# Second layer of a two-layer attention kernel: five-bank PSUM ring, weight split moved off VectorE, row maximum by difference and relu, denominator wholly on VectorE, value matmuls of two steps together

## The diff under test

- Ring of the last layer: five banks (2, 3, 4, 5, 7) in place of three. Scores keep banks 0 and 1: each `S` makes one 128x512 tile, twice as many steps, and each exponential takes 512 columns in place of 1024.
- Row maximum: for each query tile and pair of key chunks (a, b), `dif` multiplies the query with ka - kb (GpSimd makes `kd` once per head and pair), ScalarE takes the relu of it into SBUF, and one VectorE instruction adds the tile of q kb to it and takes the maximum, since max(a, b) = relu(a - b) + b. Matmuls stay at 64 tiles per head; VectorE takes 32 instructions in place of 64.
- Weight split: ScalarE makes `wh`, GpSimd `wl`, one third at a time.
- Denominator: VectorE adds all 1024 columns; GpSimd's share is gone but for the last sum of each chunk.
- `V` of steps u-3 and u-2 stand together at every odd u.
- Some small tiles are now reused from the first layer's space (left out below).

```diff
--- before.py
+++ after.py
@@ -44,14 +44,15 @@
 NEG = -1e30
 NP0, NP1 = 6, 5
 NS = 2
+NR = 2
+LOW = -3e38
 M1 = NT // 2
 U1 = NC * M1
 ACC = 6
-RING = (4, 5, 7)
+RING0, RING1 = (4, 5, 7), (2, 3, 4, 5, 7)
 MAX0 = (-1.5, 6.0, 21.0, 44.0)
 PROJ1 = (2.05, 20.5)
 STAGE1 = (2.2, 3.0, 3.7)
-SHARE = 704
 MAX1 = 1.6
 
 
@@ -103,10 +104,16 @@
             end = start + step * TPC * (c + 1)
             out += [(end + STAGE1[0], ("hi", h, c)), (end + STAGE1[1], ("lo", h, c))]
             out += [(end + STAGE1[2] + 0.3 * w, ("t", h, c, w)) for w in range(3)]
+            if c % 2:
+                out.append((end + STAGE1[2] + 0.65, ("kd", h, c // 2)))
         for c in range(NC):
             end = u + M1 * c - MAX1
             start = end - M1 if c > 1 else u - MAX1 + 0.4 if c else u - U1 + PROJ1[1] + STAGE1[2] + 0.9
-            items = [("max", h, TPC * c + i, b) for i in range(TPC) for b in range(NC)]
+            pairs = [(h, TPC * c + i, p) for p in range(NC // 2) for i in range(TPC)]
+            items = [("dif", *pairs[0])]
+            for a, b in zip(pairs, pairs[1:] + [None]):
+                items += [("dif", *b)] if b else []
+                items.append(("max", *a))
             out += [(start + (end - start) * k / len(items), item) for k, item in enumerate(items)]
             out += [(end, ("m", h, c)), (end + 1, ("q2", h, c))]
     return sorted(out, key=lambda p: p[0])
...
@@ -180,16 +188,24 @@
...
+        relu = sbuf(ctx, "relu", [P, NR, CH])
+        kd = sbuf(ctx, "kd", [P, NC // 2, CH], F32R)
+        sq2 = sbuf(ctx, "sq2", [P, TPC, D1 + 1])
...
@@ -371,11 +387,13 @@
             return seq
 
         def foreground1(u, half):
+            seq = [("S", 2 * u + half)] if u < U1 * H1 else []
             if half == 0:
-                return [("S", u)] if u < U1 * H1 else []
-            seq = []
+                return seq
             if 0 <= u - 2 < U1 * H1:
-                seq += [("V", u - 2), ("D", u - 2)]
+                if u % 2:
+                    seq += [("V", u - 3), ("V", u - 2)]
+                seq.append(("D", u - 2))
                 if (u - 1) % M1 == 0:
                     seq.append(("O", (u - 1) // M1 - 1))
             if 0 <= u - 4 < U1 * H1 and (u - 3) % M1 == 0:
@@ -409,8 +427,11 @@
         assert [s for s in SEQ0 if s[0] in ("pj", "mix")] == [
             ({"sd": "pj", "sd2": "mix"}[s[0]], s[1]) for s in NORM if s[0] != "sd3"]
         SEQ1 = merge(by_place(preparation1() + after1), U1 * H1 + 16, foreground1)
-        ring0 = Ring(SEQ0, ("max", "F", "pj", "mix", "lin"), ("k", "q", "q2", "at", "lt", "lt2"))
-        ring1 = Ring(SEQ1, ("proj", "max", "F", "y"), ("t", "q2", "zt"))
+        ring0 = Ring(RING0, SEQ0, ("max", "F", "pj", "mix", "lin"), ("k", "q", "q2", "at", "lt", "lt2"))
+        ring1 = Ring(RING1, SEQ1, ("proj", "max", "F", "y"), ("t", "dif", "q2", "zt"))
+        PAIR1 = [step[1:] for step in SEQ1 if step[0] == "dif"]
+        assert PAIR1 == [step[1:] for step in SEQ1 if step[0] == "max"]
+        SLOT1 = {pair: i for i, pair in enumerate(PAIR1)}
 
         def wait_read(eng, ring, step):
 
@@ -520,7 +541,7 @@
             sp.wait_ge(s_res, NC)
             for h in range(H1):
                 if h:
-                    sp.wait_ge(s_wh, h)
+                    sp.wait_ge(s_wh, 3 * h)
                 c0 = h * E1 * D1
                 sp.dma_start(wraw[:, 0, :], A["Wq"][:, c0:c0 + E1 * D1]).then_inc(s_w, 16)
                 for i in range(2):
...
@@ -741,7 +762,7 @@
                 if kind == "proj":
                     _, h, n, j = step
                     bank = take(ring1, step)
-                    pe.wait_ge(s_wh, h + 1)
+                    pe.wait_ge(s_wh, 3 * h + j + 1)
                     pe.wait_ge(s_xl, n // TPC + 1)
                     o, t = ps[:, bank, 0:E1 * D1], slice(P * n, P * (n + 1))
                     pe.matmul(o, xh[:, t], wh[:, j, :], start=True, stop=False)
@@ -752,34 +773,37 @@
                     pe.wait_ge(s_st1, NC * h + c + 1)
                     src = (sk1, sk2, sq1)[w]
                     chunk_transposes(ring1, step, lambda i: src[:, i, :], D1 if w == 1 else P).then_inc(s_turn1, 1)
-                elif kind == "max":
-                    _, h, it, b = step
+                elif kind in ("dif", "max"):
+                    _, h, it, p = step
                     bank = take(ring1, step)
                     wait_read(pe, ring1, ("t", h, NC - 1, 2))
-                    pe.matmul(ps[:, bank, :], q1T[:, h % 2, P * it:P * (it + 1)],
-                              k1T[:, h % 2, CH * b:CH * (b + 1)], start=True, stop=True).then_inc(s_turn1, 1)
+                    if kind == "dif":
+                        pe.wait_ge(s_kd, NC // 2 * h + p + 1)
+                        keys = kd[:, p, :]
+                    else:
+                        keys = k1T[:, h % 2, CH * (2 * p + 1):CH * (2 * p + 2)]
+                    pe.matmul(ps[:, bank, :], q1T[:, h % 2, P * it:P * (it + 1)], keys,
+                              start=True, stop=True).then_inc(s_turn1, 1)
                 elif kind == "q2":
                     _, h, c = step
                     pe.wait_ge(s_m1, NC * h + c + 1)
                     chunk_transposes(ring1, step, lambda i: sq2[:, i, 0:D1 + 1], D1 + 1).then_inc(s_turn1, 1)
                 elif kind == "S":
-                    u = step[1]
+                    s = step[1]
+                    u, i = s // 2, s % 2
                     h, c, m = u // U1, u % U1 // M1, u % M1
-                    if u >= NS:
-                        pe.wait_ge(s_exp1, u - NS + 1)
+                    if s >= NS:
+                        pe.wait_ge(s_exp1, s - NS + 1)
                     wait_read(pe, ring1, ("q2", h, c))
-                    for i in range(2):
-                        b = 2 * (u % NS) + i
-                        t = slice(P * (2 * m + i), P * (2 * m + i + 1))
-                        q = slice(CH * c, CH * (c + 1))
-                        pe.matmul(ps[:, b, :], k1T[:, h % 2, t], q1T[:, h % 2, q], start=True, stop=False)
-                        mm = pe.matmul(ps[:, b, :], k2T[0:D1 + 1, h % 2, t], q2T[0:D1 + 1, h % 2, q],
-                                       start=False, stop=True)
-                    mm.then_inc(s_sc1, 1)
+                    t = slice(P * (2 * m + i), P * (2 * m + i + 1))
+                    q = slice(CH * c, CH * (c + 1))
+                    pe.matmul(ps[:, i, :], k1T[:, h % 2, t], q1T[:, h % 2, q], start=True, stop=False)
+                    pe.matmul(ps[:, i, :], k2T[0:D1 + 1, h % 2, t], q2T[0:D1 + 1, h % 2, q],
+                              start=False, stop=True).then_inc(s_sc1, 1)
                 elif kind == "V":
                     u = step[1]
                     h, c, m = u // U1, u % U1 // M1, u % M1
-                    pe.wait_ge(s_exp1, u + 1)
+                    pe.wait_ge(s_exp1, 2 * u + 2)
                     if m == 0 and h * NC + c:
                         pe.wait_ge(s_oT1, h * NC + c)
                     for i in range(2):
@@ -922,7 +946,14 @@
                                      scale=-1.0).then_inc(s_g2, 1)
             for step in SEQ1:
                 kind = step[0]
-                if kind == "hi":
+                if kind == "w":
+                    h = step[1]
+                    act.wait_ge(s_w, 48 * (h + 1))
+                    for j in range(3):
+                        if h:
+                            wait_turn(act, ring1, ("proj", h - 1, NT - 1, j))
+                        nc.scalar.activation(wh[:, j, :], wraw[:, j, :], ACT.Copy).then_inc(s_whi, 1)
+                elif kind == "hi":
                     _, h, c = step
                     tiles = slice(TPC * c, TPC * (c + 1))
                     wait_experts(act, NT * h + TPC * (c + 1) - 1)
@@ -938,26 +969,32 @@
                     _, h, c, w = step
                     wait_turn(act, ring1, step)
                     if h >= 2:
-                        act.wait_ge(s_sc1, U1 * (h - 1))
+                        act.wait_ge(s_sc1, 2 * U1 * (h - 1))
                     rows, q = slice(0, D1 if w == 1 else P), slice(CH * c, CH * (c + 1))
                     if w == 2:
                         nc.scalar.activation(q2T[0:D1, h % 2, q], ps[0:D1, ring1.bank(step), :], ACT.Copy)
                     nc.scalar.activation((k1T, k2T, q1T)[w][rows, h % 2, q],
                                          ps[rows, ring1.bank(step), :], ACT.Copy).then_inc(s_read1a, 1)
+                elif kind == "dif":
+                    i = SLOT1[step[1:]]
+                    wait_turn(act, ring1, step)
+                    if i >= NR:
+                        wait_read(act, ring1, ("max", *PAIR1[i - NR]))
+                    nc.scalar.activation(relu[:, i % NR, :], ps[:, ring1.bank(step), :],
+                                         ACT.Relu).then_inc(s_read1a, 1)
                 elif kind == "q2":
                     _, h, c = step
                     wait_turn(act, ring1, step)
```

(87 more changed lines are left out.)

## What the kernel has to compute

```python
ss = sigmoid(x @ Ws).reshape(b, t, H, E);  sd = sigmoid(x @ Wd).reshape(b, t, H, E)
ss_g = ss * topk_mask(ss, 3);  md = topk_mask(sd, 3);  sd_g = sd * md
q5 = (x @ Wq).reshape(b, t, H, E, DH)
kv = (x @ Wkv).reshape(b, t, 2, H, E, DH);  k5, v5 = kv[:, :, 0], kv[:, :, 1]
q = einsum('bthed,bthe->bhtd', q5, sd_g)
k = einsum('bthed,bthe->bhtd', k5, ss_g)
v = einsum('bthed,bthe->bhtd', v5, ss_g)
attn = softmax(einsum('bhid,bhjd->bhij', q * DH**-0.5, k), axis=-1)
out = einsum('bhij,bhjd->bihd', attn, v)
o5 = einsum('bthd,dm->bthm', out, Wo).reshape(b, t, H, E, DIM)
x = x + einsum('bthem,bthe->btm', o5, md)
```

## Baseline

| what | value |
|---|---|
| median of 3 runs | 1856.77 us (1856.28 to 1867.85) |
| span of the profiled execution | 1857.2 us |
| busy over the span: PE, DVE, ACT, POOL | 1645.3, 1435.4, 782.5, 878.0 us |
| stretch 940 to 1080 us, busy of 140: PE, DVE, ACT, POOL | 130.18, 118.73, 50.56, 107.55 us |
| stretch 1360 to 1500 us, busy of 140: PE, DVE, ACT, POOL | 130.16, 120.09, 52.32, 108.04 us |
| granted TensorE clock in both stretches (share of full speed) | 0.99 |
| chain that ended last: PE, DVE, issue, POOL, ACT | 66%, 19%, 7%, 5%, 2% |

### One profiled run, no edit

One profiled execution on the slowest core, in us unless ns is written; L12 is line 12 of the kernel. 1 busy time (PEld: TensorE's weight loads), 2 busy tenths in 40 slices (PEclk: granted clock), 3 DMA queues, 4 the chain that ended last, 5 costly groups with the idle time before them and its releaser, 6 DMA issues.

```text
span 1857.2 us, 26270 instructions
## 1 busy us (share of the span) xinstructions
PE 1645.3 (89%) x8612; PEld 999.3 (54%) x8612; DVE 1435.4 (77%) x2387; ACT 782.5 (42%) x1046; POOL 878.0 (47%) x906
## 2 busy tenths in 40 slices
PE   3899999999999672699899899899999899899997
PEld 2555555555554361566466466466565565565554
DVE  4996785785786369888888888888898888988862
ACT  3457557567556320223433434334334234234441
POOL 2710000000000024358678589589588587687654
PEclk9799999999999775889899999999999999999996
DMA  2000000000000000000000000000000000000000
GB/s 58 1 1 1 1 1 1 1 1 1 1 1 1 11 1 11 0 11 1 11 1 2 11 1 1 11 1 1 12 1 1 11 1 1 1 1 1 1 11 13
DMA packets 12224, 9.34 MB, mean 5 GB/s; under 512 B 3840, under 2 KB 11584, under 8 KB 12096
## 3 DMA queue, kind: packets, MB, share of 16 engines
q1 hardware_dynamic: 12096, 7.66, 1.5%
HBM read 6.61 MB, written 1.05 MB: 4 GB/s over the span
## 4 chain that ended last, share of the span: by engine, by line
PE 66%; DVE 19%; issue 7%; POOL 5%; ACT 2%; SPq 0%; DMA 0%; DVEq 0%; POOLq 0%; ACTq 0%
PE ps L786 10%; PE ps L606 8%; PE ps L623 7%; PE ps L638 7%; PE ps L759 6%; PE ps L581 5%; PE ps L775 4%; PE ps L776 4%; DVE den L1283 3%; PE ps L747 3%; DVE mxp L1256 3%; PE ps L749 2%; PE ps L748 2%; POOL z L1398 2%; PE ps L797 2%
## 5 line engine op out<-in xcount | busy, mean ns | idle before, releaser
L960 ACT ACTIVATE pbuf<-ps 128x1024 f32<-128x1024 f32 x256 | 262.1, 1024 | 524.0 <-PE ps L776 520.9
L1074 DVE TENSOR_REDUCE mxp<-ps 128x1 f32<-128x512 f32 (+3 forms) x560 | 354.2, 671 | 112.2 <-PE ps L606 56.2
L1256 DVE TENSOR_REDUCE mxp<-ps 128x1 f32<-128x512 f32 x512 | 342.5, 682 | 66.8 <-PE ps L759 66.1
L875 ACT ACTIVATE pbuf<-ps 128x1024 f32<-128x1024 f32 (+3 forms) x320 | 281.7, 896 | 199.1 <-PE ps L626 98.5
L1283 DVE TENSOR_TENSOR den<-den,pbuf 128x704 f32<-128x704 f32 x224 | 292.0, 1303 | 1.1
L786 PE MATMUL ps<-pbuf,h_v 128*64 128x512 f32 x1024 | 284.4, 634 | 0.0
L759 PE MATMUL ps<-k1T,q1T 128*128 128x512 f32 x512 | 223.4, 453 | 38.7 <-DVE mxp L1256 25.1
L1383 POOL TENSOR_TENSOR den<-den,pbuf 128x320 f32<-128x320 f32 x224 | 235.0, 1049 | 42.1 <-ACT pbuf L960 26.5
L606 PE MATMUL ps<-kM,qT 128*128 128x512 f32 (+3 forms) x640 | 243.6, 427 | 9.5 <-ACT kM L862 4.3
L1238 DVE TENSOR_TENSOR gt<-ps,gate 128x320 f32<-128x320 f32 x384 | 182.6, 484 | 54.8 <-PE ps L749 51.7
L623 PE MATMUL ps<-qT,kM 128*128 128x512 f32 (+3 forms) x640 | 207.7, 399 | 8.4 <-ACT pbuf L875 8.4
(11 more groups left out here) (212 smaller groups left out, 2484.3 us busy)
## 6 DMA issues: line engine op xcount, KB each, us to landing
wraw<-in_Wkv SPq DMA_DIRECT2D x16, 160.0 KB, 2.6
wraw<-in_Wq SPq DMA_DIRECT2D x8, 160.0 KB, 2.3
out<-x SPq DMA_DIRECT2D x4, 256.0 KB, 2.3
wqkv<-in_wqkvT SPq DMA_DIRECT2D x1, 192.0 KB, 4.0
masks<-in_masks SPq DMA_DIRECT2D x1, 128.0 KB, 4.1
dft<-in_dft SPq DMA_DIRECT2D x1, 128.0 KB, 2.3
wout<-in_Wo SPq DMA_DIRECT2D x2, 64.0 KB, 2.6
ident<-in_ident SPq DMA_DIRECT2D x1, 64.0 KB, 5.7
```

The source lines that it names most:

```text
L875: nc.scalar.activation(pbuf0[:, u % NP0, :, off:CH], ps[:, b:b + 2, off:CH], ACT.Exp, scale=float(D0) ** -0.5).then_inc(s_exp, 1)
L1074: v.tensor_reduce(mxp[:, i, h:h + n, b], ps[:, ring0.bank(step), 0:w * n].rearrange("p (h k) -> p h k", h=n), AX.X, ALU.max).then_inc(s_re ...
L1256: v.tensor_reduce(mxp1[:, it % TPC, b:b + 1], ps[:, ring1.bank(step), :], AX.X, ALU.max).then_inc(s_read1d, 1)
```

## Expected

The prediction took TensorE and VectorE, both nearly full, to bound the last layer. Its terms summed to 0.1 to 0.4 us a step, likeliest 0.28, times 256 is 72 us saved: 1785 us, 8 in 10 between 1740 and 1835.

## Timing with the edit

Change in run time: -3.1%.

The changed kernel took 1802.14 us (1798.95 to 1804.45, 4 runs) beside 1862.31 us (1856.28 to 1867.97, 4 runs) for the kernel before in the same rounds: ratio 0.9691, 95% interval 0.9654 to 0.9729, so about 3.1% faster. Two of the four runs of the kernel before took 1868 us here and two 1856, while in the rounds of the experiments it took 1853 to 1859 us, and beside those medians of 1855.9 and 1855.2 us the gain would be 2.9%.

What follows compares the result with a forecast made beforehand.

Steps and rivals of the forecast that it cites:

- The weight split: VectorE in the last layer: moving the split off it saves 0.18 us a step, high part included.
- the new maximum: VectorE in the last layer: two maxima of 0.68 us become one of 0.72 us, saving 0.64 us a step.
- The values of two steps together: TensorE in the last layer: half the changeovers of about 0.1 us go, groups follow directly; saves 0.1 to 0.2 us a step.
- VectorE's relief: VectorE in the last layer, 3.55 us busy a step, ends near 3.2 to 3.3 us, some 0.3 us less.
- the 1.65 us: VectorE's denominator of 1024 columns, taken below 1.92 us because GpSimd loses about 1 us of work a step.
- the 1.15: VectorE's denominator time before the change, in us a step; widening to 1024 columns was to add 0.4 to 0.5.
- The five banks: Last layer's ring: five banks and fewer VectorE turns take most of TensorE's waits for maxima, 0.3 us a step.
- the weight loads' waits for maxima: TensorE waiting for maxima to be read from ring banks: 43 us of 560, 0.3 us a step, mostly to go.
- The denominator's move: VectorE's denominator grows from 704 to 1024 columns, costing it 0.4 to 0.5 us more a step.
- The number of steps: Last layer: the likeliest gain of 0.28 us a step was multiplied by 256 steps, giving 72 us.
- The way to the other side: Denominator at 1.92 us or more, maxima tied to ScalarE's relu: VectorE paces at 4.25 us, about 1882 us; slower had 0.06.

## Afterwards

### Why the prediction was right in the whole and wrong in its shares

The prediction said 1785 us, 8 in 10 between 1740 and 1835, from 0.28 us a step over 256 steps. Measured were 1802.14 us, 3.1% less than before; one step of heads 2 to 6 of the last layer went from 4.16 to 3.93 us. The main cause: TensorE waits less for VectorE to read the banks that TensorE needs again. Between 820 and 1700 us its weight loads waited 191.4 us in all for VectorE in the kernel before and 64.9 us in the changed one, its matmuls 57.4 and 45.2 us (the two overlap, and a weight load's wait lies partly under a running matmul). Three parts of the change were tried alone in the kernel before, and the weight split that left VectorE gained most: it made that kernel 1.3% faster (1830.36 beside 1855.23 us). Put back into the changed kernel it cost 1.8 points (hundredths of the time before), about as much as the plain maxima (1.7) or the ring of three banks (1.75).

Step by step:

- **The weight split was sized as an average, and its work was right, but not how it acts.** The prediction counted 0.18 us a step of VectorE's work. In the kernel before it is one block of 2.42 + 3.73 us, in six of the eight heads, in which no bank is read; TensorE, three banks ahead, stands idle 3.9 us each time, 23.5 us in all, and at each stall or right behind it its granted clock was at the lower level for 3.4 or 6.8 us. With the split moved alone these stalls went, and the time fell by 25 us. It was the block and not only the work: the new maximum relieves VectorE of 0.6 us a step, three times as much, and taking it back cost no more than taking back the split. The block could be seen in the waits of the kernel before: TensorE's weight loads waited for the maxima 36 times in 560 us, 43.0 / 36 = 1.2 us on average, but 4.3 us at the longest. The prediction used the total and passed over the longest.
- **The values of two steps together: this step failed.** The prediction took 0.1 to 0.2 us a step, 26 to 51 us, from how long a group holds TensorE. That time is really saved (1.87 us for two in place of 2 x 1.01 us, and half of the changeovers), but with the values apart again the changed kernel took only 7 to 11 us more, 0.4 to 0.6%, and with the values together alone the kernel before took 50 us more, 2.7%. A run of 1.87 us in which TensorE fills no bank lets VectorE, then 3.56 us busy of 4.16, run dry behind three banks, and it can't make up for that; up to some 20 of the 50 us can be TensorE's clock, which was at its lower level for 41 us more. The forecast size appears only in the last head, where nothing is prepared for VectorE to be late with: with the values together alone in the kernel before it took 6.5 us less, 0.2 us a step (134.5 to 128.0 us with the end behind it), and in the changed kernel 2.2 us less with them together than apart. The step counted TensorE's time as if VectorE were not nearly as full.
- **VectorE's relief was larger than forecast.** Forecast were 0.3 us a step (its own terms, 0.64 + 0.18 less 0.4 to 0.5, give 0.32 to 0.42), measured 3.56 to 2.95, 0.61. The new maximum takes 0.76 us (forecast 0.72), so 0.60 instead of 0.64 are saved. The denominator grew from (240.8 + 18.6) / 210 = 1.24 to (310.4 + 26.6) / 226.5 = 1.49 us a step, 0.25 and not 0.4 to 0.5: the 1.65 us were those of one addition, while the 1.15 were the additions spread over all steps, one in eight of which has a copy (716 ns) instead, and left the copies out. With plain maxima put back the changed kernel lost 1.7 points.
- **The five banks do bridge, and were right as a direction.** Back on three banks the changed kernel lost 1.75 points; alone, in the kernel before, they gave 0.8% (15 us), and cut the split's stalls from 3.9 to 2.5 us. The prediction took the weight loads' waits for maxima (43 us of 560, 0.3 us a step) as time that TensorE lost, and most of it as gained. These waits did go (65.6 to 2.1 us between 820 and 1700 us), but part of them lay under running matmuls, and waits for the gate products stayed: all parts together gained 0.24 us a step.
- **The denominator's move was no loss, as far as can be told.** With GpSimd's share put back the kernel took 0.9724 of the time before (0.9709 to 0.9738), not told apart from the whole change's 0.9691 (0.9654 to 0.9729).
- **The number of steps was taken too large.** The gain of a step was multiplied by 256. The 32 steps of the last head have no preparation beside them, and that head with the end behind it gained 1.7 us; the seven before it gained 49.5 us. The 8.9 us by which the last layer's first exponential came earlier were in no term and were not taken apart.
- **The way to the other side did not come.** It had a wider denominator of 1.92 us or more, and maxima held up by ScalarE's relu. VectorE waited for ScalarE's relu 1.5 us in the whole run (four times), and one addition of the denominator took 1.57 us on average.

The parts do not add up: undone one by one, they cost 1.8, 1.75, 1.7 and 0.6 points, 5.9 in all beside a gain of 3.1. As I read the traces, they cure the same thing, the tight coupling of two nearly full engines through a few buffers, and whichever is missing brings it back by the next buffer in the row: with the split put back the stall of 3.6 us came over ScalarE's two relu buffers and the exponential behind them, no longer over the ring. So the total came near the forecast although the shares were wrong: too much was given to grouping, too little to the split. How the rest divides between relief and ring was not settled further; the new maximum was not tried alone in the kernel before, nor was a split left on VectorE but placed where GpSimd is idle.

### What to carry to other kernels

Look in the producer's timeline for its longest single waits before summing average work: an operation that blocks the reader of a ring for longer than the ring holds costs its excess each time, however low the reader's average. Where two engines are as full as here (TensorE busy 93%, VectorE 85% of the stretch) and pass tiles through few buffers, a longer uninterrupted run on one, even if it saves that engine time, can cost more than it saves; give the ring slack first. Count only the steps that have the same work beside them. Read means per step and per instruction apart, and undo parts one by one: parts that cure the same coupling overlap.

### What the runs showed of the hardware that was not expected

The same VectorE instruction takes very different times by what GpSimd does. The low part of the weights, 960 columns from two SBUF tensors, in the kernel before (timeline): for the first head with no GpSimd instruction in the records beside it, then a denominator beside GpSimd's `z` sum, and the weights of a later head beside its `onm` product and `z` sum:

```profile
701.86 0.66 DVE L1230 CAST wh<-wraw 128x960 fp32r<-128x960 f32 x1
702.55 1.16 DVE L1231 TENSOR_TENSOR wl<-wraw,wh 128x960 fp32r<-128x960 f32 x1
...
983.06 2.94 POOL L1398 TENSOR_TENSOR z<-z,onm 128x1280 f32<-128x1280 f32 x1
...
983.49 3.27 DVE L1283 TENSOR_TENSOR den<-den,pbuf 128x704 f32<-128x704 f32 x1
...
1178.23 2.34 POOL L1394 TENSOR_TENSOR onm<-on,maskd 128x1280 f32<-128x1280 f32 x1 [4.22 <-DVE on L1292]
...
1178.66 2.42 DVE L1230 CAST wh<-wraw 128x960 fp32r<-128x960 f32 x1
...
1180.65 3.18 POOL L1398 TENSOR_TENSOR z<-z,onm 128x1280 f32<-128x1280 f32 x1
...
1181.12 3.73 DVE L1231 TENSOR_TENSOR wl<-wraw,wh 128x960 fp32r<-128x960 f32 x1
```

So `wl` takes 1.16 us alone and 3.73 us beside `z`, `wh` 0.66 and 2.42 us beside `onm`, and the addition of 704 columns 0.88 and up to 3.41 us.

The rows show one engine waiting for the other, not both slowed down. In the kernel before 142 additions of 704 columns began while a GpSimd instruction still had 0.2 us or more to go, and every one ended 0.75 to 0.76 us after that instruction did, whether it was the `z` sum of 1280 columns or an addition of 320; `wl` ended 1.02 us after `z`, `wh` 0.52 us after `onm`. The one that begins first is not delayed: in the changed kernel an addition of 1024 columns that began 0.03 us ahead of `z` took its 1.22 us, and `z` took 3.97 us and not 2.94:

```profile
1210.84 1.22 DVE L1315 TENSOR_TENSOR den<-den,pbuf 128x1024 f32<-128x1024 f32 x1
1210.87 3.97 POOL L1432 TENSOR_TENSOR z<-z,onm 128x1280 f32<-128x1280 f32 x1
```

Instructions that read PSUM hardly vary: the plain maximum took 671 to 693 ns over all its 512 instances, the gate product 471 to 493 ns, and the new maximum, one operand in PSUM and one in SBUF, 671 to 694 ns. The Trainium skill, "GPSIMD Engine Reference", section Specifications, says that GpSimd's SBUF interfaces are shared with VectorE and that contention arises with instructions in a two-port mode or with two SBUF inputs; this case's rows agree for the additions with two SBUF inputs (0.88 us alone, up to 3.41 us beside GpSimd) and for those that read PSUM, and `wh`, a cast with one SBUF input, was held as well. This waiting is also why the split was a block of 6.1 us: it stood where GpSimd gates and adds up a finished chunk. Without that company the first head's took 0.66 + 1.16 = 1.8 us.

The 69 additions of 1024 columns with no GpSimd instruction in the records beside them took 1215 to 1227 ns. The Trainium skill, "VectorE: DVE Perf Modes", section "The TRN2 errata", has (N + 151) / 0.96 ns for a float32 `tensor_tensor`; an estimate by it for N = 1024 is 1224 ns, and the trace agrees.

TensorE's granted clock fell at the stalls. In the kernel before it was 1.0 up to the stall that ended at 1185.51 us, 0.5 (the level of 1.2 GHz) from 1186.4 to 1189.8 us, and 1.0 again behind; TensorE had been idle for 3.92 us before. The same group of value matmuls took 1.98 us at the lower level and 1.08 us at the higher:

```profile
1186.62 1.98 PE L786 MATMUL ps<-pbuf,h_v 128*64 128x512 f32 x4
...
1190.71 1.08 PE L786 MATMUL ps<-pbuf,h_v 128*64 128x512 f32 x4
```

So the matmuls right behind a stall were slow as well. Between 820 and 1700 us the clock was at the lower level for 27.3 us in the kernel before, 13.7 us with the split moved alone, 13.7 us in the changed kernel, and 44.4 us in the changed kernel with the split put back. Not every such stretch follows a stall: the changed kernel has three without one.
